# Batch 0's key/value projection ahead of the queries in a cross-attention, self-attention and feed-forward kernel

**Profiler page.** The page is one execution under the profiler, slowest core; times in us unless marked ns, Lnnn a source line. Parts: engine busy times, 40 slices in busy tenths (PEclk is TensorE's granted clock), DMA queues, the critical chain, the costliest instruction groups (busy, mean ns, idle before and its releaser), DMA issues.

```text
span 980.9 us, 18130 instructions
## 1 busy us (share of the span) xinstructions
PE 858.5 (88%) x6736; PEld 732.4 (75%) x6736; DVE 680.3 (69%) x1419; ACT 529.2 (54%) x889; POOL 434.1 (44%) x397
## 2 busy tenths in 40 slices
PE   2889788999999989889999998999878698578897
PEld 1778777887788778778888877888766487456785
DVE  7554565766767656687767676677896539877666
ACT  2464646566575556557566665766773247522222
POOL 5544555568565634565666574332332122400020
PEclk9989999999999989999999999999999799888999
DMA  9768866967778555668768649553822042022201
GB/s 279 202 226 240 230 176 186 236 194 207 202 209 234 163 143 138 171 202 212 222 189 236 175 153 256 152 143 76 223 66 87 1 172 87 1 83 90 86 1 43
DMA packets 81996, 156.70 MB, mean 160 GB/s; under 512 B 13043, under 2 KB 21235, under 8 KB 81779
## 3 DMA queue, kind: packets, MB, share of 16 engines
q1 hardware_dynamic: 81908, 155.55, 55.5%
HBM read 83.15 MB, written 22.02 MB: 107 GB/s over the span
## 4 chain that ended last, share of the span: by engine, by line
PE 57%; DVE 18%; POOL 7%; DMA 6%; SPq 5%; issue 4%; ACT 3%; ACTq 0%; DVEq 0%; POOLq 0%
PE ps L700 8%; POOL clo L494 5%; PE ps L673 5%; PE ps L674 5%; PE ps L675 4%; PE ps L688 4%; PE ps L663 4%; PE ps L665 4%; PE ps L664 4%; DMA craw<-in_ctxT 3%; PE ps L718 3%; SPq L363 2%; DVE ptlo L1153 2%; PE ps L719 2%; PE ps L758 2%
## 5 line engine op out<-in xcount | busy, mean ns | idle before, releaser
L925 ACT CAST pthi<-ps 128x512 f16<-128x512 f32 x256 | 149.7, 586 | 225.6 <-PE ps L700 225.5
L494 POOL TENSOR_TENSOR clo<-craw,chi 128x512 fp32r<-128x512 f32 x128 | 169.0, 1350 | 121.9 <-DVE chi L1052 68.5
L700 PE MATMUL ps<-ident,sm 128*128 128x128 f32 x1024 | 160.7, 280 | 40.7 <-DVE ptlo L1153 40.2
L1153 DVE TENSOR_TENSOR ptlo<-ps,pthi 128x512 f16<-128x512 f32 x256 | 173.6, 682 | 27.4 <-ACT pthi L925 27.0
L700 PEld LDWEIGHTS ps<-ident,sm 128*128 128x128 f32 x1024 | 118.0, 142 | 64.4 <-DVE ptlo L1153 30.0
L673 PE MATMUL ps<-whi,chi 128*128 128x256 f32 x512 | 156.7, 306 | 8.3 <-DVE rest L1128 4.2
L919 ACT ACTIVATE sm<-sm,nb 128x1024 f32<-128x1024 f32 x128 | 147.9, 1155 | 0.2
L674 PE MATMUL ps<-whi,clo 128*128 128x256 f32 x512 | 146.3, 286 | 0.0
L675 PE MATMUL ps<-wlo,chi 128*128 128x256 f32 x512 | 146.1, 285 | 0.0
L663 PE MATMUL ps<-chi,whi 128*128 128x512 f32 x256 | 111.0, 434 | 5.2 <-issue 3.6
L673 PEld LDWEIGHTS ps<-whi,chi 128*128 128x128 f32 x512 | 99.4, 194 | 11.5 <-POOL clo L494 5.0
(11 more groups left out here) (168 smaller groups left out, 1854.3 us busy)
## 6 DMA issues: line engine op xcount, KB each, us to landing
kst<-kparts SPq DMA_DIRECT2D x384, 128.0 KB, 3.5
craw<-in_ctxT SPq DMA_DIRECT2D x128, 256.0 KB, 4.9
lora_scratch<-x_sb SPq DMA_DIRECT2D x24, 256.0 KB, 3.6
x_sb<-in_fqT SPq DMA_DIRECT2D x24, 256.0 KB, 3.0
x_sb<-in_fsT SPq DMA_DIRECT2D x24, 256.0 KB, 3.5
x_sb<-lora_scratch SPq DMA_DIRECT2D x24, 256.0 KB, 4.5
w_scratch<-f_hi SPq DMA_DIRECT2D x24, 256.0 KB, 2.1
w_scratch<-x_sb SPq DMA_DIRECT2D x24, 256.0 KB, 2.6
```

Source lines behind the costliest of these rows:

```text
L494: nc.gpsimd.tensor_tensor(clo[:, g % 2, k], craw[:, g % 2, k], chi[:, g % 2, k].bitcast(F32), ALU.subtract).then_inc(s_c_lo, 1)
L700: mm = nc.tensor.transpose(ps[:, 4 + n % TB, ksl(y)], sm[:, h % 2, ksl(4 * t + y)], ident[:])
L925: nc.scalar.copy(pthi[:, n % PTR], ps[:, 4 + n % TB].rearrange("p (y q) -> p y q", y=4)).then_inc(pt_hi, 1)
L1153: nc.vector.tensor_tensor(ptlo[:, n % PTR], ps[:, 4 + n % TB].rearrange("p (y q) -> p y q", y=4), pthi[:, n % PTR], ALU.subtract).then_inc ...
```

**Timings so far.**

| what | value |
|---|---|
| measured time, median of 3 runs | 990.75 us (979.78 to 991.81) |
| the profiled execution | 982.66 us, its span 980.9 us |
| TensorE busy, matmuls | 858.5 us, 88% of the span |
| VectorE busy | 680.3 us, 69% |
| ScalarE busy | 529.2 us, 54% |
| GpSimd busy | 434.1 us, 44% |
| chain that ended last | TensorE 57%, VectorE 18%, GpSimd 7%, DMA 6%, issue of SyncE's DMAs 5% |

**Computes.**

```python
x = x + cross_attention(layernorm(x), ctx, ctx, mask)   # 16 heads of 32, Wq Wk Wv Wo with biases
x = x + self_attention(layernorm(x))                    # 16 heads, causal, layernorm before Wo
x = x + ffn(layernorm(x))                               # 3 blocks of two 512x512 linears, h + lin(gelu(ln(lin(h))))
# the ffn weights: w = (q / 7.5 - 1) * repeat(scale, 16); y = x @ w.T + bias + (x @ la.T) @ lb.T, rank 32
# cross_attention: softmax(where(mask == 0, -inf, q k^T / sqrt(32))) v, over 2048 context rows for each batch
```

**Change tried.** The key weights, the first two context chunks and the value weights are loaded first, and tokens, query weights, constants and mask behind them. VectorE makes both parts of the first chunk. The transposes of the tokens stand at step -23 and the four query products at steps -20, -18, -16 and -14, in banks that the scores use later; the query weights have buffers of their own. The query store is issued at step -11, its wait stands at step -7 directly ahead of the first query stack, and the first round's key stacks stand at step -11 or later. The low-rank products go from steps -28 to -5, one each, to steps -17 to -2, three in two steps. Context quarters are loaded and rounded one by one: where a chunk's last tile is a key tile, a quarter's load waits for that tile's products of this quarter alone, and VectorE rounds quarters 0 and 2 and ScalarE 1 and 3, in two steps, where one engine rounded a whole chunk. The key weights of the second half of the heads are split two tiles earlier. The dequantisation of feed-forward weights starts at step 8 with 6.5 steps for each chunk, from step 4 with 7.

```diff
...
-WSTEP = [4 + 7 * j if j < NW // 2 else 107 + 7 * (j - NW // 2) for j in range(NW)]
-LSTEP = [j - 28 for j in range(NW)]
+WSTEP = [8 + 13 * j // 2 if j < NW // 2 else 107 + 7 * (j - NW // 2) for j in range(NW)]
+LSTEP = [2 * j // 3 - 17 for j in range(NW)]
+QSTEP = -20
...
+def high_count(g, k):
+    return k + 1 if g < 2 else KD + 2 * (g - 2) + k // 2 + 1
+def quarter_step(g, k):
+    early = k < 2 and TILES[LAST_USE[(g - 2) % NKC]][0] == "k"
+    return chunk_step(g) - (1 if early else 0)
...
+            def ctx_load(g, k):
                 i, c = g // NKC, g % NKC
                 if g >= 2:
-                    last = NTILE * ((g - 2) // NKC) + LAST_USE[(g - 2) % NKC]
-                    sp.wait_ge(kv_mm, last + 1)
-                for k in range(KD):
-                    sp.dma_start(craw[:, g % 2, k], ctxT_v[:, k, (i % 4) * S2 + 512 * c:(i % 4) * S2 + 512 * c + 512]
-                                 ).then_inc(s_c[g % 2][k], 16)
-            ctx_load(0)
-            load_kv_weights(0, wraw)
-            sp.dma_start(b_k[:, :, 0:2], bk.rearrange("p (a m) -> p a m", a=2)).then_inc(s_cst, 16)
+                    old, last = (g - 2) // NKC, LAST_USE[(g - 2) % NKC]
+                    if TILES[last][0] == "k" and k < KD - 1:
+                        sp.wait_ge(s_cr[(g - 2) % NKC], (KD - 1) * old + k + 1)
+                    else:
+                        sp.wait_ge(kv_mm, NTILE * old + last + 1)
+                sp.dma_start(craw[:, g % 2, k], ctxT_v[:, k, (i % 4) * S2 + 512 * c:(i % 4) * S2 + 512 * c + 512]
+                             ).then_inc(s_c[g % 2][k], 16)
+            sp.dma_start(wraw[:, 0], wview(wkT)[:, :, 0:256]).then_inc(s_w[0], 16)
+            for k in range(KD):
+                ctx_load(0, k)
+            sp.dma_start(b_k[:, :, 0:2], bk.rearrange("p (a m) -> p a m", a=2)).then_inc(s_bk, 16)
+            sp.dma_start(wraw[:, 1], wview(wvT)[:, :, 0:256]).then_inc(s_w[1], 16)
+            for k in range(KD):
+                ctx_load(1, k)
+            sp.dma_start(x_sb[:], x.rearrange("(b p) d -> p b d", p=P)).then_inc(s_x, 16)
+            sp.dma_start(wq_raw[:], wview(wqT)).then_inc(s_wq, 16)
+            sp.dma_start(b_q[:], bq).then_inc(s_cst, 16)
...
-            sp.wait_ge(s_q, KD)
-            ctx_load(1)
-            q_store = q_dram.rearrange("s (m p) t -> p s m t", p=P)
-            sp.wait_ge(s_qh, KD)
-            sp.wait_ge(s_ql, KD)
-            for part in range(2):
-                sp.dma_start(q_store[:, part], qparts[:, part].bitcast(F32)).then_inc(q_out, 16)
-            sp.wait_ge(q_out, 32)
+            sp.dma_start(mraw[:], mask).then_inc(s_m, 16)
+            def load_lora():
+                for t, src in enumerate((f_la, f_lbT)):
+                    for quad in range(4):
+                        sp.dma_start(lora_raw[32 * quad:32 * quad + 32, t], src.rearrange("f r d -> r f d")).then_inc(w_lora, 16)
+            def store_queries():
+                q_store = q_dram.rearrange("s (m p) t -> p s m t", p=P)
+                sp.wait_ge(s_qh, KD)
+                sp.wait_ge(s_ql, KD)
+                for part in range(2):
+                    sp.dma_start(q_store[:, part], qparts[:, part].bitcast(F32)).then_inc(q_out, 16)
...
-            stack_queries(0)
             for n in range(-NG - AHEAD, NT):
                 for g in range(2, NKC * NI):
-                    if chunk_step(g) == n:
-                        ctx_load(g)
+                    for k in range(KD):
+                        if quarter_step(g, k) == n:
+                            ctx_load(g, k)
+                if n == -NG + 3:
+                    load_lora()
+                if n == QSTEP + 9:
+                    store_queries()
+                if n == QSTEP + 13:
+                    sp.wait_ge(q_out, 32)
+                    stack_queries(0)
...
+                            if i == 0:
+                                made = max(made, QSTEP + 9 + 2 * h + half)
...
-                    if n == max(-NG, 16 * (q - 1) - 7):
+                    if n == max(QSTEP + 14, 16 * (q - 1) - 7):
...
-            pe.wait_ge(s_id, 5)
-            pe.wait_ge(s_xn, 1)
-            for k in range(KD):
-                for b in range(B):
-                    mm = nc.tensor.transpose(ps[:, k, ksl(b)], xn0[:, b, ksl(k)], ident[:])
-                mm.then_inc(s_t0, 1)
-            pe.wait_ge(s_wq_lo, 1)
-            pe.wait_ge(s_t0l, KD)
-            pe.wait_ge(s_wq_lo, 1)
-            pe.wait_ge(s_t0l, KD)
-            for m in range(KD):
-                split_product(ps[:, 4 + m], [(chi[:, 1, k, ksl(m)], clo[:, 1, k, ksl(m)], xnT_hi[:, k], xnT_lo[:, k])
-                                             for k in range(KD)], s_q)
+            def ctx_ready(g, k):
+                if g == 0:
+                    pe.wait_ge(s_c_lo0, k + 1)
+                else:
+                    pe.wait_ge(s_c_lo, KD * (g - 1) + k + 1)
+            def tokens_transposed():
+                pe.wait_ge(s_id, 5)
+                pe.wait_ge(s_xn, 1)
+                for k in range(KD):
+                    for b in range(B):
+                        mm = nc.tensor.transpose(ps[:, 4 + k, ksl(b)], xn0[:, b, ksl(k)], ident[:])
+                    mm.then_inc(s_t0, 1)
+            def queries(m):
+                if m == 0:
+                    pe.wait_ge(s_wq_lo, 1)
+                    pe.wait_ge(s_t0l, KD)
+                wait(pe, s_ql, m - 1)
+                split_product(ps[:, m % 2], [(wq_hi[:, k, ksl(m)], wq_lo[:, k, ksl(m)], xnT_hi[:, k], xnT_lo[:, k])
+                                                 for k in range(KD)], s_q)
...
+                elif kind == "k" and m % NTILE == LAST_USE[c]:
+                    mm.then_inc(s_cr[c], 1)
...
-                if n in LSTEP:
-                    lora_product(LSTEP.index(n))
+                if n == QSTEP - 3:
+                    tokens_transposed()
+                for m in range(KD):
+                    if n == QSTEP + 2 * m:
+                        queries(m)
                 for piece in range(pieces_by(n - 1), pieces_by(n)):
                     kv_part(piece // KD, piece % KD)
+                for j in range(NW):
+                    if n == LSTEP[j]:
+                        lora_product(j)
...
-                for g in range(3, NKC * NI, 2):
-                    if chunk_step(g) + 2 == n:
-                        ctx_hi(g)
-                if 0 <= n - (LSTEP[0] - 4) < 2 * NF:
-                    lora_high(n - (LSTEP[0] - 4))
-                if n - 1 in LSTEP:
-                    lora_copy(LSTEP.index(n - 1))
+                for g in range(2, NKC * NI):
+                    for k in (1, 3):
+                        if chunk_step(g) + 2 + k // 2 == n:
+                            ctx_hi(g, k)
+                if n == QSTEP - 7:
+                    query_weights_high()
+                if n == QSTEP - 3:
+                    tokens_high()
+                for m in range(KD):
+                    if n == QSTEP + 2 * m + 1:
+                        queries_high(m)
+                if 0 <= n - (LSTEP[0] - 2) < 2 * NF:
+                    lora_high(n - (LSTEP[0] - 2))
+                for j in range(NW):
+                    if n - 1 == LSTEP[j]:
+                        lora_copy(j)
...
             kv_weights_hi(0, 0, wraw)
-            ctx_hi(0)
+            for k in range(KD):
+                ctx_hi(0, k)
+                dve.wait_ge(s_c_hv, k + 1)
+                nc.vector.tensor_tensor(clo[:, 0, k], craw[:, 0, k], chi[:, 0, k].bitcast(F32), ALU.subtract).then_inc(s_c_lo0, 1)
...
+                if n == tile_step(4 * NTILE - 3) + 1:
+                    kv_weights_hi(1, 0, wraw1)
                 if n == tile_step(4 * NTILE - 1) + 1:
-                    kv_weights_hi(1, 0, wraw1)
                     kv_weights_hi(1, 1, wraw1)
+                if n == QSTEP - 7:
+                    token_statistics()
+                if n == QSTEP - 6:
+                    rstd(mark, lambda value: dve.wait_ge(s_vec, value), range(B))
+                    tokens_normed()
+                if n == QSTEP - 2:
+                    tokens_low()
+                if n == QSTEP:
+                    mask_bias()
+                for m in range(KD):
+                    if n == QSTEP + 2 * m + 1:
+                        queries_low(m)
                 for m in range(NTILE * NI):
                     if tile_step(m) + 1 == n:
                         rest_part(m)
-                for g in range(2, NKC * NI, 2):
-                    if chunk_step(g) + 2 == n:
-                        ctx_hi(g)
                 if n in (NG * (NI - 1) + 8, NG * (NI - 1) + 16, NG * (NI - 1) + 24):
                     weight_hi(n % NG // 8 - 1)
                 if 0 <= n < NT:
                     weights_lo(n)
-                if 0 <= n - (LSTEP[0] - 4) < 2 * NF:
-                    lora_stack(n - (LSTEP[0] - 4))
+                for g in range(2, NKC * NI):
+                    for k in (0, 2):
```

(122 more changed lines are left out.)

32 lines of the change are left out of this document (12 added, 20 removed).

**Estimate beforehand.** TensorE was taken to bound the kernel, but not the start, where transfers set a second floor. 990.75 us less 17 us from the start and 7 us from the rounds gave 967 us, between 954 and 982 us.

**After the run.** Change in run time: -1.0%.

The changed kernel takes 976.75 us, the median of 20 runs (966.98 to 981.59), against 990.92 us for the kernel before (20 runs, 979.78 to 999.45). The medians are 14.2 us apart; the ratio over the runs is 0.9895, with a 95% interval of 0.9869 to 0.992, which makes it 10.4 us. The forecast was 967 us and about 24 us less. The profiled execution took 966.98 us and is the fastest of its 20; that of before took 982.66 us and is among the fast ones of its kernel as well.

What follows compares the result with a forecast made beforehand.

Steps and rivals of the forecast that it cites:

- The larger term: Stretch before the first softmax transposes: ends at 88 us instead of 105.1 us, 17 us saved.
- key/value work starts at 9 us: Start of the kernel: key/value tiles begin at an estimated 9 us, once first weights and context are there, instead of 35.34 us.
- no more than 3 us of waits would be added to the 85 us of work: Start: a stretch without gaps ends at 85 us; 3 us allowed for query store, stacks and low-rank stores give 88 us.
- both floors: Up to 105.1 us: TensorE's 76.4 us of work and 84.5 us of DMA transfers, taken as limits of the start.
- the late query store would make the first scores wait: Start: with transfers not moving up, only some 8 us come off, ending near 981 us; within 2% had chance 0.39.
- Seven us back in the rounds: Rounds after the start: 5 us from waits for the softmax weights' low part, 2 us at the weight switch between batches.
- the early key split: Switch of weights between batches, in the rounds: 2 us counted back.
- what was forecast to TensorE's wait for the low part of the softmax weights: Rounds: rounding two quarters per engine behind the softmax work gives back 5 us of 40.2 us of waiting.

**Why the prediction was wrong in size.**

The prediction was right that the kernel gets faster, and its 967 us is the time of the fastest executions; but it expected 24 us off, and 14.2 us came off by the medians (976.75 for 990.92 us), 10.4 us by the ratio (0.9895, 0.9869 to 0.992). Its sum had 17 us from the start, the stretch ahead of the first softmax transposes, and 7 us from the rounds behind it. The larger term had the wrong sign, so that the direction came out right is partly luck.

**Main cause.** The gain was expected in the start, and the start became longer: the first softmax transposes come at 114.3 us instead of 105.1 us, where 88 us had been forecast. What ends it is the chain of low-rank products and their stores, which the change moved into the last steps; three steps earlier, with nothing else changed, it let the transposes come at 108.3 us. With the new start alone, and everything else of the change but the shifted dequantisation put back, the kernel took 986.34 us against 989.68 us (ratio 0.9977, 0.9947 to 1.0007): no gain that can be told from none. What the change gains comes from its other parts, in the rounds behind the start.

**That key/value work starts at 9 us** was right: its first product starts at 8.49 us instead of 35.34 us.

**That no more than 3 us of waits would be added to the 85 us of work** is the step that failed. The traced start is 8.5 us to TensorE's first product, 78.2 us of work, and 27.6 us in which it stands idle behind that product, where 3 us were allowed. The sum took both floors, TensorE's 76.4 us and 84.5 us of transfers, as if their work could be packed from the beginning. The change itself forbids that: it moves the low-rank products to the last steps ahead of the softmax. From 40 to 60 us the DMA engines have a share of 0.24 (0.54 before), SyncE's queue stands still for 13.1 us until the first low-rank product is copied, and the 24 low-rank stores begin at 57.6 us (50.1 before), although TensorE began 27 us earlier. From there a chain sets the pace that the sum did not have: product, copy into one of four buffers, turn in SyncE's queue, store, landing, next copy. ScalarE waits 24.6 us for stores to land (14.1 before), TensorE 5.9 us for a copy in the middle and 10.1 us for the last one at the first softmax transposes. The turn in the queue is the longest link: a median of 5.9 us from the seventh store on (2.7 before), behind the query store and key stacks, which the change put at the same place, and context quarters; from issue to landing it is a median of 3.7 us.

That this chain ends the start was shown by moving the low-rank products three steps earlier and nothing else: eleven instead of six stores then go ahead of the query store, the first transposes came at 108.3 us, the 10.1 us wait was gone, and the kernel took 971.96 us. With eight buffers instead of four they came at 109.9 us, and 2.7 us of that wait were left (971.99 us). The intervals of both ratios (0.9853, 0.9788 to 0.9919; 0.9824, 0.9739 to 0.9909) overlap that of the change, so the shift of the start is what the traces show, not a proven gain in time. Both starts are still longer than the 105.1 us of before. No run moved the key stacks or the query store, and the DMA engines have a share of 0.86 from 60 us on; whether the order of the queue or the transfers behind it keeps the start there stays open.

**That the late query store would make the first scores wait** was named as the way to a smaller gain, at the price of an end near 981 us. In the changed kernel the scores wait only 4.4 us, and not for the store: it has landed by 78.2 us, and the load of the stacked queries is issued at 86.24 us, in its turn in the queue. With eight buffers that turn comes at 88.97 us, 8 us after the store has landed, and TensorE waits 14.0 us for the load.

**That the clock would stay up** was assumed without a word. From 60 to 114.3 us the granted clock is 0.78 (0.90 from 60 to 105.1 us before): it is at 1.2 instead of 2.4 GHz from 77.2 to 94.2 us and again from 107.9 us on, and falls each time within one of TensorE's waits. In the start this costs little: the same work takes TensorE 78.24 us instead of 76.44 us.

**Seven us back in the rounds** was too little: the first six take 494.4 us instead of 513.8 us. With only the start kept they take 507.4 us; with quarter loads and the early split of the key weights added, and only the rounding as before, 500.9 us; with the rounding by quarters 494.4 us. These steps of some 6.5 us rest on one trace each, and five rounds of unchanged code differed by 4.7 us in sum between two traces, so single rounds over all eight traces show more. The first round took 81.8 to 85.6 us in the six traces with the new start, and 89.4 and 90.3 us in the two with the old one. The third took 81.0 to 84.0 us in the four with the early key split, and 87.2 to 90.6 us in the four without. The fourth took 82.0 to 83.5 us in the five with rounding by quarters, and 85.6 to 87.3 us in the three without. Of the early key split it was shown by putting it back alone: a wait of 3.6 us returns and the third round goes from 82.6 to 87.2 us. The forecast sized it at 2 us and did not count the clock, which is at its lower level for 6.8 us around that wait.

**The rounding by quarters** does what was forecast to TensorE's wait for the low part of the softmax weights, and more: 29.9 us in the first six rounds before, 0.8 us after. But 11.2 us of waiting for GpSimd's low part of the context take its place. Its size in time is not settled: put into the kernel before, alone, it gave 976.57 us (ratio 0.9896, 0.985 to 0.9942), as much as the whole change; taken out of the changed kernel, it cost nothing that can be seen (977.12 us, 0.9907, 0.9865 to 0.9949). One trace of each, with clocks of their own, cannot decide between the 4.4 to 6.5 us that they show and the 13.7 us of the medians of the kernel before and that with the rounding added. Why the first round is shorter behind the new start was not separated either; the shifted dequantisation and the transfers that stand further ahead both come with it.

**The last part** of the traced pair, 6.7 us shorter, is the same code at a granted clock of 0.94 instead of 0.90, and no effect of the change.

**What to carry to other kernels.**

When work is moved from the front of a stretch into its end, look for the side chain that has to be through before the next stretch opens: here 24 products went through four buffers, each freed by a landed store, and the stores took turns with key stacks and the query store in one queue. Beginning 7.5 us later cost 9.2 us, and moving the products three steps earlier gave 6.0 us back. Sums of busy time give floors only; they say nothing of a transfer engine left at a share of 0.24 for 20 us because what it should carry has not been made yet. And a gap of TensorE can cost more than its length: with a wait of 3.6 us put back alone, its round took 4.6 us more, at a granted clock of 0.96 instead of 0.98.

**What the runs showed of the hardware.**

VectorE's subtraction of two 128x512 tensors took 2.71 us once and 0.69 us three times in the changed kernel's first 12 us. The long one runs beside a subtraction of GpSimd, and 2.16 of its 2.71 us lie within that; it took 2.71 us in all six traces with the new start. VectorE's timeline, and GpSimd's below it:

```profile
5.64 2.71 DVE L1140 TENSOR_TENSOR clo<-craw,chi 128x512 fp32r<-128x512 f32 x1
...
8.82 0.69 DVE L1140 TENSOR_TENSOR clo<-craw,chi 128x512 fp32r<-128x512 f32 x1
```

```profile
5.36 2.44 POOL L497 TENSOR_TENSOR wlo<-wraw,whi 128x1024 fp32r<-128x1024 f32 x1 [3.08 <-DVE whi L1100]
```

The first key product, at 8.49 us, waits for that subtraction. It also needs the low part of the key weights that GpSimd makes until 7.80 us, so no more than 0.7 us of the start lie in this meeting. The Trainium skill, GPSIMD Engine Reference, Specifications, says that GpSimd shares its SBUF interfaces with VectorE and contends with VectorE's instructions that have two SBUF inputs; the trace agrees, with 2.71 us for 0.69 us. A subtraction with one input in PSUM, VectorE's low part of the softmax weights, took 0.68 to 0.69 us in all 256 cases, beside GpSimd's work or not. No run here took the meeting away, so its cost is read from this one place.
